# Whole-tile mask matmuls and a regrouped operand preparation in the second attention of a two-layer network

**Trace summary.** The page is one execution under the profiler, slowest core; times in us unless marked ns, Lnnn a source line. Parts: engine busy times, 40 slices in busy tenths (PEclk is TensorE's granted clock), DMA queues, the critical chain, the costliest instruction groups (busy, mean ns, idle before and its releaser), DMA issues.

```text
span 1229.8 us, 25417 instructions
## 1 busy us (share of the span) xinstructions
PE 896.5 (73%) x9999; PEld 546.0 (44%) x9999; DVE 807.1 (66%) x1873; ACT 572.4 (47%) x1044; POOL 383.8 (31%) x638
## 2 busy tenths in 40 slices
PE   3678753475573124698989898989999941989888
PEld 1344422354443022365656565656656630344344
DVE  4545536889876801678686868686878617766754
ACT  2333322232221202075757575756566632768756
POOL 0121223444533062645454536363621100011000
PEclk7799985767676555599999999999999985999999
DMA  3000000000000114242525252434343020000000
GB/s 103 9 1 1 1 19 0 1 0 1 1 0 14 40 51 121 86 126 75 141 58 147 65 139 74 124 89 111 101 111 80 9 85 10 1 18 10 10 18 18
DMA packets 70577, 63.59 MB, mean 52 GB/s; under 512 B 30492, under 2 KB 62716, under 8 KB 70456
## 3 DMA queue, kind: packets, MB, share of 16 engines
q1 hardware_dynamic: 69016, 60.59, 18.4%
q10 hardware_dynamic: 1440, 1.33, 0.4%
HBM read 34.02 MB, written 27.36 MB: 50 GB/s over the span
## 4 chain that ended last, share of the span: by engine, by line
PE 46%; DVE 16%; issue 10%; POOL 6%; ACT 5%; DMA 1%; SPq 1%; POOLq 0%; ACTq 0%; DVEq 0%
PE bank L1796 10%; PE bank L1364 6%; PE bank L1341 3%; PE bank L1314 2%; PE bank L1306 2%; PE bank L689 2%; PE bank L1322 2%; PE bank L1303 2%; PE bank L690 2%; PE bank L1296 2%; PE bank L1101 1%; DVE bank L1444 1%; PE bank L1332 1%; ACT 4g L1861 1%; PE bank L1372 1%
## 5 line engine op out<-in xcount | busy, mean ns | idle before, releaser
L1570 ACT ACTIVATE ET<-bank 64x512 f32<-64x512 f32 x128 | 75.5, 590 | 103.1 <-PE bank L1332 102.2
L1796 PE MATMUL bank<-act,h 128*128 128x512 f16 x512 | 112.3, 379 | 0.1
L1565 ACT ACTIVATE ET<-bank 128x768 f32<-128x768 f32 x128 | 103.2, 806 | 2.4
L1444 DVE TENSOR_TENSOR bank<-bank,W 128x256 f32<-128x256 f32 x128 | 54.7, 428 | 73.2 <-PE bank L1296 73.2
L1898 DVE TENSOR_TENSOR act<-4f,act 128x512 f16<-128x512 f32 x96 | 66.4, 691 | 55.4 <-ACT act L1851 55.2
L1449 DVE TENSOR_TENSOR bank<-bank,WT 128x256 f32<-128x256 f32 x128 | 55.3, 432 | 57.1 <-PE bank L1322 57.1
L1454 DVE TENSOR_REDUCE mo<-bank 128x4 f32<-128x512 f32 x128 | 87.8, 686 | 2.8 <-PE bank L1306 2.5
L1364 PE MATMUL bank<-ET,vv 128*32 128x128 f32 (+2 forms) x1792 | 88.9, 323 | 0.8 <-DVE O L1479 0.8
L1303 PE MATMUL bank<-KB,QO 128*64 128x128 f16 x512 | 54.4, 231 | 40.3 <-DVE bank L1444 40.3
L1796 PEld LDWEIGHTS bank<-act,h 128*128 128x128 f16 x512 | 49.7, 98 | 60.0 <-issue 2.0
L1851 ACT ACTIVATE act<-4f 128x512 f16<-128x512 f32 x96 | 60.4, 629 | 27.8 <-DVE 4f L1911 25.8
(11 more groups left out here) (316 smaller groups left out, 2336.6 us busy)
## 6 DMA issues: line engine op xcount, KB each, us to landing
QO<-scr_q SPq DMA_DIRECT2D x32, 324.0 KB
KA<-scr_a SPq DMA_DIRECT2D x32, 252.0 KB
KB<-scr_k SPq DMA_DIRECT2D x32, 168.0 KB
scr_a<-dk SPq DMA_DIRECT2D x8, 288.0 KB, 2.6
KC<-scr_k SPq DMA_DIRECT2D x32, 72.0 KB
X<-in_x SPq DMA_DIRECT2D x8, 256.0 KB, 6.6
scr_q<-std SPq DMA_DIRECT2D x8, 256.0 KB, 2.5
scr_k<-std SPq DMA_DIRECT2D x8, 256.0 KB, 2.3
```

The lines of the kernel that those rows point to most:

```text
L1444: dve.tensor_tensor(half(psD, 1), half(psD, 1), over(W[:, h * HB:(h + 1) * HB], NT), ALU.mult).then_inc(s_wq, 1)
L1565: act.activation(ET[n % NE][:, T:SEG * P], psXT[:, 0:NP * P], ACT.Exp).then_inc(s_expo, 1)
L1570: act.activation(to[0:HB, :], psDT[0:HB, :], ACT.Exp)
L1796: m = pe.matmul(to, l, r, start=n == 0, stop=n == len(todo) - 1)
```

**Starting point.**

| | before |
|---|---|
| median of 3 | 1232.36 us (1231.07 to 1236.66) |
| profiled execution | 1231.07 us, span 1229.8 us |
| PE busy | 896.5 us (73%) |
| VectorE busy | 807.1 us (66%) |
| ScalarE busy | 572.4 us (47%) |
| GpSimd busy | 383.8 us (31%) |
| stretch 540 to 760 us: PE, VectorE, ScalarE busy | 203.33, 167.37, 138.66 of 220 us, granted TensorE clock 1.00 |
| stretch 760 to 980 us: PE, VectorE, ScalarE busy | 204.83, 169.03, 139.10 of 220 us, granted TensorE clock 1.00 |

**Reference program.**

```python
def exterior(p1, p2):
    L = p1[..., _PI] * p2[..., _PJ] - p1[..., _PJ] * p2[..., _PI]
    n = jnp.clip(jnp.linalg.norm(L, axis=-1, keepdims=True), 1e-12)
    return L / n
...
return {'x': ..., 'w_qkv': ..., 'w1_write': ..., 'w2_write': ..., 'w1_read': ..., 'w2_read': ...,
        'decay_logits': jnp.full((H,), 4.6), 'bias_scale': jnp.full((H,), 0.1), ...}
```

**Change tried.** The two half-height mask matmuls of each layout (64 output rows each, the same moving columns) become one of 128 output rows. In the preparation, the slots are laid out anew: the first transposition of the line coordinates goes one step later on PE and ScalarE, and the second follows in the next step. VectorE's four slots of decay and remainder work become two. ScalarE converts the decayed keys before it copies the second transposition. GpSimd's second Newton iteration ends a slot, and one blank slot is gone.

```diff
@@ operands_pe
-            yield from blank(6)
+            yield from blank(7)
             for j in range(2):
...
                 m.then_inc(s_LT, 1)
-                yield from blank(2)
+                yield
@@ operands_dve
-            yield from blank(3)
+            yield from blank(4)
             for j in range(2):
...
                     for a in range(1, NT):
                         dve.tensor_tensor(dk32[:, off[a]:off[a + 1]], ps[:, 0:P * a], Dk[:, KX // 2 - P * a:], ALU.mult)
-                    yield
                     v = dve.tensor_tensor(tiles(dkn32), half(ps, 0), over(Dk[:, KX // 2 - HB:], NT), ALU.mult)
...
                 v.then_inc(s_dec32, 1)
-                if j:
-                    yield
                 dve.tensor_tensor(lo, ps, hi, ALU.subtract).then_inc(s_rawlo, 1)
                 yield
@@ operands_act
-            yield from blank(6)
-            act.wait_ge(s_LT, 2 * b + 1)
-            if b:
-                act.wait_ge(s_wline, 224 * b)
-            act.activation(part(raw, 2), psA[0:NR, :], ACT.Copy).then_inc(s_raw, 1)
-            yield from blank(2)
-            act.wait_ge(s_LT, 2 * b + 2)
-            act.activation(part(raw, 0), psA[0:NR, :], ACT.Copy).then_inc(s_raw, 1)
-            for j, (to, x, near, x_near) in enumerate(((part(dk, 0, KX), dk32, dkn, dkn32), (part(dq, 0), dq32, dqn, dqn32))):
-                act.wait_ge(s_dec32, 2 * b + j + 1)
-                act.activation(to, x, ACT.Copy)
-                act.activation(part(near, 0, T // 2), x_near, ACT.Copy).then_inc(s_d16, 1)
+            yield from blank(7)
+            for j in range(3):
+                if j:
+                    act.wait_ge(s_dec32, 2 * b + j)
+                    act.activation(part(dk, 0, KX) if j == 1 else part(dq, 0), dk32 if j == 1 else dq32, ACT.Copy)
+                    act.activation(part(dkn if j == 1 else dqn, 0, T // 2), dkn32 if j == 1 else dqn32, ACT.Copy).then_inc(s_d16, 1)
+                if j < 2:
+                    act.wait_ge(s_LT, 2 * b + j + 1)
+                    if j == 0 and b:
+                        act.wait_ge(s_wline, 224 * b)
+                    act.activation(part(raw, 2 - 2 * j), psA[0:NR, :], ACT.Copy).then_inc(s_raw, 1)
                 yield
@@ operands_pool
-                if i == 1:
+                if i < 2:
                     yield
...
-            yield from blank(4)
+            yield from blank(3)
@@ on_diagonal
-                for z in HALVES:
-                    m = pe.matmul(tiles(psD[z, :]), sh.identh[:, z], over(maskq, NT), start=False, stop=True, skip_group_check=True)
-                m.then_inc(s_own, 1)
+                pe.matmul(tiles(psD), sh.identh, over(maskq, NT), start=False, stop=True, skip_group_check=True).then_inc(s_own, 1)
@@ on_diagonal_by_key
-                for z in HALVES:
-                    m = pe.matmul(half(psDT[z, :], 0), sh.identh[:, z], over(maskk, NT), start=False, stop=True, skip_group_check=True)
-                m.then_inc(s_ownT, 1)
+                pe.matmul(half(psDT, 0), sh.identh, over(maskk, NT), start=False, stop=True, skip_group_check=True).then_inc(s_ownT, 1)
```

**Forecast.** The head loop was taken as bound by TensorE in most steps, by VectorE in the few with decay work. About 5 us for width changes, +1 for seven batches and -1 for the first sum to +5: 1237 us, range 1222 to 1247.

**Outcome.** New time over old: 1.0104, so slower.

The change made the kernel slower: 1246.21 us median (1244.64 to 1248.97, 6 runs) against 1233.74 us (1231.07 to 1236.66, 6 runs). The ratio is 1.0104, 95% interval 1.0084 to 1.0125.

The account below looks back on a forecast made before the run.

Parts of the forecast that it names:

- merging the halves would save no streaming: Mask pair in the head loop: the halves already overlap, one whole matmul streams in the second's place, so nothing is saved.
- a change of tile width has a price: TensorE queue around the mask: each change costs some 0.05 to 0.10 us; by query one is added in about 96 heads.
- The discount: Width changes by query in the head loop: of 96 x 0.07, 7 us, only about 5 us lie on the path.
- by key the switch only moves: Mask by key: merging adds no change of tile width, only moves it from behind the mask to ahead of it.
- the regrouping costs 0.2 us a batch: Regrouped preparation: four steps stretched by VectorE become two stretched more and two nearly plain, +0.2 us a batch, +1 for seven.
- the first batch would gain 1 us: First batch's preparation: its key conversion now overlaps, -1 us.
- The other side, 25 us back from the stagger of the halves: Mask pairs: if the 0.10 us between halves is real delay, 256 pairs return up to 25 us; faster by over 0.5%: 0.2.

**Why the prediction was right in its direction and in the price of the width, and too small.**

**The main cause.** The scores are made by query and, transposed, by key, each with a causal mask. The 128-wide mask by query adds a change of tile width on TensorE in 96 of 128 heads, and each costs 0.10 to 0.11 us, seldom more, on the path that sets a head's period. With that mask alone merged the kernel took 1241.70 us against 1232.23 us, a ratio of 1.0082 (1.0055 to 1.0108), of the full change's 1.0104. The rest comes from the regrouped preparation of the next batch's operands, that is from the new slots (the step in which each piece of it stands): alone it took 1237.17 us, 1.0047 (1.0029 to 1.0066). It lengthened TensorE's longest idle time in the fully clocked batches from 1.40 to 2.28 us, and behind some of those idle times the clock went to half for about 3.4 us.

The forecast was 1237 us with a range up to 1247, and the chance given to slower by over 0.5% was 0.38, less than the 0.42 for within 0.5%. The measured 1246.21 us lies 0.8 us inside the range, and two of its six runs lie outside. That it fell inside is partly luck: the half-clock stretches, for which the sum had no term, took 4.2 us in the profiled execution and differ from one kernel to the next.

The 14.21 us of the profiled head loop divide as follows. The masks are 8.56 us by the run with them alone. Three half-clock stretches are 2.15 - 0.70, 2.01 - 0.70 and 2.12 - 0.70 us, together 4.2 us. About 1.5 us remain for the slots; with the slots alone changed it was 1.8 us. Ahead of the loop the new slots gave back 1.2 us.

**That merging the halves would save no streaming: right.** The halves already ran side by side, the second starting 0.10 us after the first with 0.21 us of streaming each. The whole mask stands in the place of the second half, and the stretch from its start to the next matmuls stayed at 0.31 to 0.32 us. In the heads where 128-wide matmuls follow, so that no switch is added, a head became only 0.04 to 0.06 us shorter.

**That a change of tile width has a price: right, but mis-sized.** It was put at 0.07 us and counted on the path in about five heads of seven, 5 us. A head's period grew by 0.10 to 0.11 us, in nearly all of the 96 heads: roughly 96 x 0.105 - 32 x 0.045 = 8.6 us, near the 8.56 of the run. The discount was wrong. With the masks alone merged, the heads in the steps in which VectorE multiplies the next batch's coordinates by the decay, where TensorE waits for VectorE, grew by 0.09 to 0.12 us as well. There VectorE itself waits, once a step, for matmuls that stand behind the mask in TensorE's queue (the first ones by key), and this wait grew with the gap. VectorE's timeline in one such step of the kernel before, and in the same step with both masks merged:

```profile
705.64 0.43 DVE L1449 TENSOR_TENSOR bank<-bank,WT 128x256 f32<-128x256 f32 x1 [0.24 <-PE bank L1322]
```

```profile
708.26 0.43 DVE L1445 TENSOR_TENSOR bank<-bank,WT 128x256 f32<-128x256 f32 x1 [0.35 <-PE bank L1320]
```

The step thus has a path through both engines, and what is added on TensorE lies on it. With the mask cut to four 32-wide matmuls the gap stood ahead of it too, and vanished behind it where 32-wide matmuls follow; those heads took 0.01 to 0.04 us less, and only those followed by 128-wide ones took 0.10 to 0.12 us more.

On the wait at a change of width the Trainium skill states, in "TensorEngine Tiling (Array Packing)", Key Properties: "Changing tiling mode (not just tile) drains the TensorE". The trace agrees: a gap of 0.09 us where the width goes from 64 to 128, and none where it stays 64, though there too the type goes from f16 to bf16.

**That by key the switch only moves: right.** With the query side alone merged the kernel was at 1.0082 of the kernel before, with both at 1.0086.

**That the regrouping costs 0.2 us a batch: near for the slots, and it missed the clock.** (0.2 us in seven batches is 1.4 us, which was put down as 1.) With the slots alone changed, the loop grew by 1.8 us beside the half-clock stretches: 0.09 us in a fully clocked batch without one, 0.52 in the first batch, where the clock rose to full at 528 us instead of 524, and 0.95 in the seventh, where 0.32 came in a head with a wait for a DMA. In the full change, of four steps stretched by VectorE (1.75 us and 0.6 us came off two of them) two became longer by 1.96 and 0.7 us. The step that failed is that the price of a longer wait was taken to be the wait alone. VectorE's decay products, near copy, remainder and next statistics now stand in one step, so TensorE idles for 2.28 us at once. Behind two such idle times, and behind one of 1.73 us, the clock was at half for about 3.4 us (0.51 and 0.53 granted behind the two). Each stretch cost 1.3 to 1.5 us on top. With two reductions added to VectorE in the kernel before (idle time 2.33 us, old slots) such stretches appeared; with two of three decay products left out under the new slots (1.48 us) none was left between 560 and 960 us, and the kernel took 1226.86 us against 1232.62, part of it for the work left out.

The Trainium skill describes a clock gate that activity releases, with half and full clock as its two states, in "TensorE: Matmul & The Clock Gate", What's actually happening. The trace agrees: 0.51 and 1.00 in stretches that begin alike, 1.2 and 2.4 GHz.

**That the first batch would gain 1 us: right, 1.2 us.** From the first batch's decay products to the first weighing 27.37 us passed instead of 28.60, and with the new slots alone 27.36. The loop still began at 492.11 us instead of 492.08, since in this execution the work ahead of that piece, which the change leaves alone, ended 1.3 us later.

**The other side, 25 us back from the stagger of the halves: it didn't happen.** One matmul starts no earlier than the second half did.

**What stays open.** Which idle time of 2.28 us is followed by half clock isn't settled. In the profiled execution of the full change, the one that ended at 709.9 us was followed by full clock and those that ended at 644.2 and 774.2 us by half, with the same work ahead of all three. Each kernel was profiled once, so how many stretches its other runs had isn't known. Nor is it shown why the head with a change of width grows by 0.105 us where the gap itself reads 0.09.

**What to carry to other kernels.**

Before merging narrow matmuls, see in the timeline whether they overlap, and count the changes of tile width along the queue, not the matmuls: here each change cost 0.1 us, and merging gained, 0.04 to 0.06 us, only where the next matmuls already had the new width. When work on another engine is packed into fewer steps, look at the longest idle time of TensorE that results, not only at the sum. Don't discount an added cost because its engine waits in that step: see whether the engine it waits for waits in turn. Compare periods head by head between two traces: a repeated +0.10 us and an occasional +1.4 us are two causes that a total can't separate. And compare the start of a loop from a common point shortly ahead of it, not from the start of the program, whose scatter can hide a microsecond.

**What the runs showed of the hardware that was not expected.**

In the kernel after, PE was busy for 202.76 us of the 220 us from 540 to 760 us. Inside such a loop, a TensorE idle time of 2.28 or 2.33 us was followed by about 3.4 us at half clock in 9 of 15 cases: in 2 of 5 in the kernel after, 4 of 5 with the new slots alone, 3 of 5 with the added VectorE work. Shorter ones went both ways: one of 1.73 us in the kernel after and one of 1.66 us in the kernel with added VectorE work were followed by half clock, one of 1.72 us with the new slots alone and one of 1.94 us with the mask as four 32-row matmuls were not, and none up to 1.56 us was, among those read in the fully clocked batches. A stretch cost 0.4 to 1.5 us.
